# Projecting batches 1 to 7 inside the attention loop of a transformer block, one batch ahead, through one spare PSUM bank

**Profiler page.** One profiled execution on the slowest core, in us unless ns is written; L12 is line 12 of the kernel. 1 busy time (PEld: TensorE's weight loads), 2 busy tenths in 40 slices (PEclk: granted clock), 3 DMA queues, 4 the chain that ended last, 5 costly groups with the idle time before them and its releaser, 6 DMA issues. The chain is left out here.

```text
span 6778.8 us, 129462 instructions
## 1 busy us (share of the span) xinstructions
PE 6051.7 (89%) x48633; PEld 4286.8 (63%) x48633; DVE 5773.9 (85%) x4253; ACT 5874.9 (87%) x5994; POOL 83.2 (1%) x209
## 2 busy tenths in 40 slices
PE   7799999999999999999999999999999999956665
PEld 4566666666666666666666666666666666635555
DVE  6499889988999889988998899889988888867775
ACT  1399999999999999999999999999999999942222
POOL 0000000000000000000000000000000000000000
PEclk8899999999999999999999999999999999977777
DMA  7522112221222112211221122112221111122220
GB/s 276 214 78 78 55 46 71 77 61 46 63 79 65 49 55 80 71 48 53 75 81 46 49 76 77 56 45 69 80 60 46 46 48 48 46 68 59 60 60 22
DMA packets 461279, 471.21 MB, mean 70 GB/s; under 512 B 163508, under 2 KB 343636, under 8 KB 457000
## 3 DMA queue, kind: packets, MB, share of 16 engines
q1 hardware_dynamic: 455208, 456.62, 21.9%
q0 software_dynamic: 5376, 5.30, 0.3%
HBM read 291.45 MB, written 170.20 MB: 68 GB/s over the span
## 5 line engine op out<-in xcount | busy, mean ns | idle before, releaser
L693 ACT ACTIVATE a_wave<-a_ps_turn 128x1024 f32<-128x1024 f32 x5120 | 4915.1, 1376 | 55.3 <-DMA vs_d<-p_v_tot 41.5
L705 DVE SCALAR_TENSOR_TENSOR a_weight<-a_wave,a_head_c,a_weight 128x2048 f32<-128x2048 f32 x1536 | 3613.1, 2352 | 81.6 <-ACT a_wave L693 0.5
L629 PE MATMUL a_ps_turn<-a_q_r,a_k_r 64*128 64x512 f32 x20480 | 3368.0, 397 | 324.6 <-ACT a_wave L693 303.7
L629 PE MATMUL a_ps_turn<-a_q_r,a_rounder 64*128 64x512 f32 x20480 | 3224.6, 391 | 5.4 <-issue 5.4
L629 PEld LDWEIGHTS a_ps_turn<-a_q_r,a_k_r 64*128 64x128 f32 x20480 | 1943.1, 184 | 1543.9 <-ACT a_wave L693 862.9
L629 PEld LDWEIGHTS a_ps_turn<-a_q_r,a_rounder 64*128 64x128 f32 x20480 | 1964.1, 185 | 229.8 <-issue 9.5
L705 DVE SCALAR_TENSOR_TENSOR a_weight<-a_wave,a_head_c 128x2048 f32<-128x2048 f32 x512 | 1203.3, 2350 | 533.5 <-ACT a_wave L693 533.5
L687 ACT ACTIVATE a_weight<-a_weight,a_head_c 128x2048 f32<-128x2048 f32 x512 | 1190.2, 2325 | 34.6 <-issue 29.3
L649 PE MATMUL a_ps_out<-a_weight,a_v_r 128*32 128x512 f32 x4096 | 546.4, 605 | 8.5 <-ACT a_weight L687 6.8
L649 PEld LDWEIGHTS a_ps_out<-a_weight,a_v_r 128*32 128x32 f32 x4096 | 80.6, 108 | 193.7 <-issue 183.0
L1038 PE MATMUL Bk<-ident,logits 128*127 128x128 f32 x128 | 30.2, 431 | 124.5 <-ACT logits L1125 124.5
(11 more groups left out here) (240 smaller groups left out, 2049.2 us busy)
## 6 DMA issues: line engine op xcount, KB each, us to landing
a_q_r<-qs_d SPq DMA_DIRECT2D x256, 320.0 KB
qs_d<-a_q_hl SPq DMA_DIRECT2D x224, 320.0 KB, 4.5
a_k_r<-k_d SPq DMA_DIRECT2D x512, 128.0 KB
a_q_r<-qs_d SPq DMA_DIRECT2D x256, 160.0 KB
k_d<-p_k_hl SPq DMA_DIRECT2D x8, 4096.0 KB, 14.9
a_k_r<-k_d SPq DMA_DIRECT2D x512, 64.0 KB
o_d<-a_out SPq DMA_DIRECT2D x512, 34.0 KB
num<-o_d SPq DMA_DIRECT2D x32, 512.0 KB
```

The source lines that it names most:

```text
L629: last = nc.tensor.matmul(ps_turn[slot_of(r, s, f)][:, half, :], exact(w(rows[half])), exact(q_r[rows[half], k, f, :]), start=(i == 0), st ...
L693: nc.scalar.activation(wave[:, s // 2 % 2, f, s % 2, :], ps_turn[slot_of(r, s, f)][:].rearrange("p a b -> p (a b)"), ACT.Sin, scale=TURN_I ...
L705: return v.scalar_tensor_tensor(both(weight[:, i, :, :]), both(wave[:, i % 2, f, :, :]), head_c[:, k, f:f + 1], to, ALU.mult, ALU.add)
```

**Starting point.**

| | us |
|---|---|
| median of 3 runs (6781.31 to 6786.8) | 6783.4 |
| span of the profiled execution, first to last instruction | 6778.8 |
| PE busy | 6051.7 |
| DVE busy | 5773.9 |
| ACT busy | 5874.9 |
| POOL busy | 83.2 |

**Reference program.**

```python
q = (x @ Wq.T + bq).reshape(B, L, H, hd).transpose(0, 2, 1, 3)   # B=8, L=1024, H=16, hd=16
k = (x @ Wk.T + bk).reshape(B, L, H, hd).transpose(0, 2, 1, 3)
v = (x @ Wv.T + bv).reshape(B, L, H, hd).transpose(0, 2, 1, 3)
sim = jnp.einsum('bhid,bhjd->bhij', q, k) / jnp.sqrt(hd) / temp
for fi, freq in enumerate([31.0, 37.0, 41.0, 43.0, 47.0]):
    scores = scores + alpha[:, fi] * jnp.sin(TWO_PI * sim / freq + phi[:, fi])
w = jax.nn.sigmoid(scores)
w = w / (jnp.sum(w, axis=-1, keepdims=True) + 1e-10)
out = jnp.einsum('bhij,bhjd->bhid', w, v)
```

**Modification.**

`project_qkv` becomes `project_first`, which works on batch 0 alone. Its weights, biases, identity and the next x move into `Shared`. Within it k and q are handled in two halves of 128 features, the first half is stored and the first head's operands are loaded from it, and the second half is stored behind these loads. Its v is stored in two pieces.

The other batches are projected during the attention on the batch before, in sixteen rounds through the free bank `ps_work`: four rounds that transpose x (head 1, one behind each odd tile), four for q (heads 2 to 5), four for k (heads 6 to 9) and four for v (heads 10 to 13). A round of q, k or v is cut into two pieces, one behind tile 1 and one behind tile 3. DVE takes each result out of `ps_work`: x in heads 1 and 2, q, k and v ahead of pair 2 of their head. It also adds beta to x (head 3), sums x (heads 4 and 5, half each) and splits k (heads 7 to 10). `split_q` moves from heads 1 to 8 to heads 4 to 11 and reads q from SBUF, so that `q_d` and its stores and fetches are gone. SP stores k in four pieces of 1 MB, v in four pieces and x in one, and loads the x after next in head 14.

PE and ACT loop over batches of 16 heads now (six iterations). 640 fills of a batch don't divide by three, so the last fill of a batch takes slot 1 and two fills at the edge of a batch wait for one sine more. The first sine of each tile goes straight into `weight`, and ACT instead of DVE waits until the ring's slot is free; the first of DVE's four additions works in place.

The core of the diff, with the round's functions on PE and DVE:

```diff
-        def heads_in_turn(eng, body):
-
-            for g in range(8):
-                body(g, g % 2, g % 3)
-            with eng.Fori(1, HEADS // 6 - 1, 1) as six:
-                for j in range(2, 8):
-                    body(6 * six + j, j % 2, j % 3)
...
+                def turn_x(b, n):
+
+                    pe.wait_ge(x_next, 16 * (b + 1))
+                    wait_pos(pe, work_free, ROUNDS * b + n)
+                    for t in range(4):
+                        last = nc.tensor.transpose(ps_work[:, t * P:(t + 1) * P],
+                                                   x_in[:, n // KC * 4 + t, n % KC * P:(n % KC + 1) * P], ident[:])
+                    last.then_inc(work_done, 1)
+
+                def project(b, w, n, c):
+
+                    if c == 0:
+                        pe.wait_ge(work_free, ROUNDS * b + 4 + 4 * w + n)
+                    ins = nc.tensor.matmul(ps_work[:], w_t[:, w, c, n % KC * P:(n % KC + 1) * P], x_t[:, c, halved(n // KC)],
+                                           start=(c == 0), stop=(c == KC - 1))
+                    if c == KC - 1:
+                        ins.then_inc(work_done, 1)
...
+                                pe.wait_ge(sines, NF * n + f + 1 + (i + SLOTS in (FILLS - 1, FILLS + 1)))
...
+                        if ahead(b) and j == TURN_HEAD and s % 2 == 1:
+                            turn_x(b, s // 2)
+                        if ahead(b) and Q_HEAD <= j < K_HEAD and s in (1, 3):
+                            project(b, 0, j - Q_HEAD, s // 2)
+                        if ahead(b) and K_HEAD <= j < V_HEAD and s in (1, 3):
+                            project(b, 1, j - K_HEAD, s // 2)
+                        if ahead(b) and V_HEAD <= j < V_HEAD + 4 and s in (1, 3):
+                            project_v(b, j - V_HEAD, s // 2)
...
+                                wait_pos(act, weighted, p - RING + 1)
...
+                    if j == TURN_HEAD and i > 0:
+                        draw_x(b, i - 1)
...
+                    if j in (4, 5) and i == 0:
+                        dve.wait_ge(work_free, ROUNDS * b + 4)
+                        v.tensor_reduce(x_sum[:, j - 4, bass.ds(b + 1, 1)], x_t[:, j - 4, :], AX.X, ALU.add).then_inc(x_summed, 1)
+                    if Q_HEAD <= j < K_HEAD and i == 2:
+                        draw_q(b, j - Q_HEAD)
+                    if K_HEAD <= j < V_HEAD and i == 2:
+                        draw_k(b, j - K_HEAD)
+                    if K_HEAD < j <= V_HEAD and i == 0:
+                        split_k(b, j - K_HEAD - 1)
+                    if K_HEAD < j <= V_HEAD and i == 2:
+                        turn_k(b, j - K_HEAD - 1)
+                    if V_HEAD <= j < V_HEAD + 4 and i == 2:
+                        draw_v(b, j - V_HEAD)
```

More of the change, by code:

```diff
@@ L94, in __init__ @@
         self.cleared, self.const_ready = sem("a_cleared"), sem("const_ready")
[L95 to L101, removed]
+        self.x_next, self.x_kept, self.x_summed = sem("x_next"), sem("x_kept"), sem("x_summed")
+        self.k_kept, self.v_kept = sem("k_kept"), sem("v_kept")
     def load_qk(self, sp, g, k, b, j, qs_d, k_d, ph_d):
@@ L181, in _ @@
[L181 to L206, removed]
@@ L325, in _, with project @@
+                def project(n, m, out, done):
+                    for half in range(2):
+                        for c in range(KC):
+                            last = nc.tensor.matmul(out[:, 2 * m + half, :], w_t[:, n, c, m * P:(m + 1) * P],
+                                                    x_t[:, c, half * HALF:(half + 1) * HALF], start=(c == 0), stop=(c == KC - 1))
+                    last.then_inc(done, 1)
                 for m in range(KC):
+                    project(0, m, hi, q_summed)
+                    project(1, m, lo, k_summed)
@@ L450, in _ @@
-                last.then_inc(tot_ready, 1)
+                        v.scalar_tensor_tensor(q_hl[:, f, 1, :].bitcast(F32R), whole, rate[:, m, f:f + 1],
+                                               q_hl[:, f, 0, :], ALU.mult, ALU.subtract).then_inc(q_split, 1)
+                dve.wait_ge(rate_in, 32)
+                draw_q(0)
+                split_k(0)
+                split_q(0)
+                draw_q(1)
+                split_k(1)
+                dve.wait_ge(v_summed, 1)
+                for n in range(4):
+                    last = v.tensor_tensor(v_sb[:, 2 * n:2 * n + 2, :], hi[:, n, :].rearrange("p (a b) -> p a b", a=2),
+                                           sh.bv_row[:].unsqueeze(1).broadcast_to([P, 2, D]), ALU.add)
@@ L602, in _, with batches @@
+                def batches(body):
+                    for j in range(H):
+                        body(0, j)
+                    with sp.Fori(1, B - 2, 1) as b:
+                        for j in range(H):
+                            body(b, j)
+                    for b in (B - 2, B - 1):
+                        for j in range(H):
+                            body(b, j)
+                    body(B, 0)
+                batches(body)
                 for k in range(2):
                     sp.wait_ge(stored[k], 32 * HEADS)
+                sp.wait_ge(x_kept, 16 * B)
@@ L722, in body @@
                     for i in range(PAIRS):
-                        if i in (1, 3) and 1 <= j <= H // 2 and (not isinstance(b, int) or b < B - 1):
-                            split_q(b, 2 * j - 2 + i // 2)
+                        if ahead(b):
+                            next_batch(b, j, i)
+                        if isinstance(b, int) and b == B - 1 and (j, i) == (1, 2):
+                            dve.wait_ge(tot_done, 1)
+                            for m in range(KC):
+                                last = v.tensor_scalar(v_tot[:, m, :], ps_work[:, m * B:(m + 1) * B], sh.bv_tot[:, m:m + 1], None, ALU.add)
+                            last.then_inc(tot_ready, 1)
                         n, p = g * U + 2 * i + 1, g * PAIRS + i
-                        if i == 2 and after(g):
+                        if i == 2 and after(b, j):
                             dve.wait_ge(weighted, PAIRS * g)
```

480 lines of the change are left out of this document (246 added, 234 removed).

**Forecast.** Attention was taken to be as long as ACT's sines and tanh. From the 6778.8 us span, - 191 - 34.4 + 16 + 3 + 3 + 4 gave 6579.4; plus 4.6 for the median, 6584, range 6550 to 6610 (0.66).

**Effect.** The edit saved 2.8% of the run time.

The changed kernel takes 6594.5 us (median of 4 runs, 6593.54 to 6598.64), the kernel before beside it 6785.0: a ratio of 0.9723 with a 95% interval of 0.9709 to 0.9736. The forecast was 6584, ten less, with the result inside its range. The profiled execution spans 6596.9 us, 181.9 less than before.

What follows compares the result with a forecast made beforehand.

Steps and rivals of the forecast that it cites:

- First stage, -191: Before the attention: following batch 0 through the new order, first sine at about 107 instead of 298.0 us, gaining 191 us.
- The bounds of 95 to 125: First sine in us: 95 if loads don't hold back stores, 125 if everything issues at a busy queue's slower rate.
- Loop edges, -34.4: PE's and ACT's loop: 18 edges of 2.64 us (47.6) become five over batches (13.2), gaining 34.4 us.
- The rival in which a longer body costs three times as much: PE's and ACT's loop edges cost three times as much, 13.2 becomes 40 us: total 6611 us; chance 0.05.
- PE's pieces, +3: 168 projection pieces on PE, 1.08 us each, mostly hidden by filled slots: cost 3 us, up to 12.
- it was to be wrong if ACT waits for PE at every pair 1 and 2: Sign of failure in the attention; ACT's waits for PE were expected under 20 us.
- The rival on PE: PE becomes the bound at the pieces if a switch drains 0.3 us, not 0.1: 59 us instead of 3, 6640; chance 0.10.
- DVE's lateness, +16: Attention: DVE's 22 us added work per batch makes ACT wait 2.3 us in each of seven batches, 16 us.
- my lower bound's reason: DVE's lateness could cost 0: operations overlap by some 0.05 us each, which the recursion feels 20 times.
- Batch edges, +3: Waits at a batch's edge start one fill a sine later: ACT waits 0.1 to 0.4 us, seven times, 3 us.
- Clock, +4: PE's clock can fall where ACT waits and PE idles: four falls of 1.1 us, 4 us (0 to 30).
- the slower rival: PE's clock falls to 1.2 GHz at each of 168 pieces, costing 235 us: 6819 us; chance 0.04.

Runs made afterwards that it cites:

- experiments 5 and 8: 5: kernel after, first-stage transfers reordered, 6590.7 us. 8: plus four pieces, DVE spread, no PE/ACT loop, 6550.6 us; two further orders, 6552.7 and 6546.1 us.
- experiment 3: Kernel before with PE's and ACT's loop over twelve heads rather than six: 6755.4 us.
- experiment 4: Kernel after with PE's and ACT's attention streams written out for all eight batches, no loop on these two: 6582.0 us.
- experiment 2: Kernel after with each matmul of the pieces of q and k done twice, v's pieces as before: 6684.6 us.
- experiment 6: Kernel after with each round of q, k and v cut into four pieces of half the columns, except round 0 of a batch: 6569.1 us.
- experiment 1: Kernel after with every q, k and v piece multiplying only 64 columns (v 2 x 32) rather than 512, same places, waits and weights: 6568.6 us.
- experiment 9: Kernel with four pieces per round (6569.1 us), DVE's stream written out for all eight batches instead of a loop: 6596.6 us.
- experiment 5: Kernel after with the first stage's transfers in another order, nothing computed differently: 6590.7 us.

**Why the prediction was right, and where it wasn't.**

The total was right within 10.5 us, since its largest term was; that it came so close is in part luck. Like for like, on the profiled span, it missed by 17.5 us (6579.4 against 6596.9): 7.9 in the first stage, 7.1 in the attention and 2.5 behind it. The 4.6 us that I added for the median over the profiled span came out as -2.4, since the profiled run was the slowest of four. And within the attention PE was priced 25.6 too low, DVE 14 and the clock 4 too high, which nearly cancelled.

- **First stage, -191: measured -183.1.** The times up to 44 us held. v came at 55.0 as forecast. SP was busy with the 24 small DMAs to 39.1 (38 forecast), so that k's first store was issued at 39.6, though its half was ready at 33.2. The loads began at 60.26, 3 us later than forecast, and took 22.4 us (22). The term mis-sized most is the last 8 MB: from their first issue (82.75) to the last landing (112.5) they took 29.8 us, not 23. From there to the first sine it was 2.3 us, not 5. The orders tried in experiments 5 and 8 were worth at most 7 us; that the rest is bytes and small packets in a row is argued. The bounds of 95 to 125 held, the lower one in no order that I tried.
- **Loop edges, -34.4: measured -35.7.** Five steps of 2.87 us (14.4), with 0.49 of each the late fill, so an edge is 2.4 us and the five are 11.9, against 47.6 before; experiment 3 gave 2.64 for a body twice as long and experiment 4 nothing without the loop. The rival in which a longer body costs three times as much is out.
- **PE's pieces, +3: measured +28.6.** This is the step that failed, and by the prediction's own sign: it was to be wrong if ACT waits for PE at every pair 1 and 2, and the view above has 94 such waits for 168 pieces, where these pairs grew. The piece was sized right: 1.05 us from its start to the next fill, 1.08 forecast, and so was the fill's lateness, 0.50 (1954.15 - 1953.65) against 0.53. The free lateness was not. I set it at 0.91 us, two sines of 0.917 less a fill of 0.92. The timeline of the kernel after, at the first piece of a head:

```profile
1952.38 1.27 ACT L693 ACTIVATE a_weight<-a_ps_turn 128x1024 f32<-128x1024 f32 x1
...
1953.10 1.13 PE L617 MATMUL a_ps_work<-a_x_t,a_w_t 128*128 128x512 f32 x2
...
1953.28 4.05 ACT L693 ACTIVATE a_wave<-a_ps_turn 128x1024 f32<-128x1024 f32 x4
...
1954.15 0.50 PE L581 MATMUL a_ps_turn<-a_q_r,a_k_r 64*128 64x512 f32 x2
```

  A sine holds its slot for 1.27 us (1952.38 to 1953.65), though the next one starts after 0.90. A fill reaches its sine 1.24 us after it starts (experiment 2), not 0.92. The slot free at 1953.65 is wanted again at 1953.28 + 2 x 0.917 = 1955.11, so the fill may start by 1953.87: 0.22 us late is free, not 0.91. It started at 1954.15, 0.28 past that, and the pair was 0.24 us longer. The second piece costs 0.31. After them the pairs are 10.93 and 10.92, 0.2 back in two. In sum 0.34 a head. The rival on PE had the mechanism, "PE becomes the bound at the pieces", and the wrong reason: no switch drains for 0.3 us. Twice the columns added 0.86 us (experiment 2), so that of a piece's 1.05 us some 0.2 are left for its two switches, the 0.1 each of the forecast. Experiment 6 nearly doubled the switches and gained 25 us. The Trainium skill's rule in TensorEngine Tiling (Array Packing), Key Properties, that a change of tiling mode drains TensorE, may hold; two switches with a short piece between them take at most 0.57 us together here (1944.76 to 1945.33 in experiment 1, where the fill was waiting for its slot until 1945.28), and cost nothing.
- **DVE's lateness, +16: measured +2.0,** all in batch 0. The operations were sized right, and my lower bound's reason, an overlap that the recursion feels, decided: four sums take 9.42 us from start to start, so a pair of 11.04 leaves 1.62 us and not 1.53, and the operations between them pack to 7.16 us a head (two splits of q at 2.12, draw, turn and copy 1.86, split of k 1.06), not 7.34. The lateness grows by 7.16 - 6.48 = 0.68 a head in heads 7 to 10, not 1.22, and stops 0.45 us short of the limit (experiment 6). In straight code 1.41 us are left, it grows by 1.5, and ACT waits: batch 0 alone had such code. In the kernel after PE's loss hid more than half of even that, by stretching the heads: 2.0 us against 4.4 in experiment 6.
- **Batch edges, +3: measured 7 x 0.49 = 3.4** (experiment 4). **Clock, +4: measured 0.** The granted clock is 1.00 over the attention, in the pairs with pieces and at the batch edges too, so the slower rival is out. In the kernel before it fell to 1.2 GHz behind nine of the 18 edges, for 3.4 us each (once 6.8), and these nine steps are 1.3 us longer on average than the other nine (47.5 against 46.2).
- The terms so measured make -35.7 + 3.4 + 28.6 + 2.0 = -1.7 for the attention, where the trace has -1.3.

**What to carry to other kernels.**

Add up the work of each engine per period of the pipeline, not only its idle time before one instruction: a piece of 1.05 us did not fit where PE had 0.5 us over per pair, and the same work in halves fitted for nothing. Lateness that a ring of buffers forgives is counted from when a slot is really free to when the data is really readable (0.22 us here, not 0.91). And take the loop away from engines that wait at its edge (1.7 to 2.6 us each here), but time an engine that is nearly full in both forms: DVE was slower without it.

**What the hardware showed that I had not expected.**

- DVE issues the same instructions 0.05 us apart more in straight code than in a loop: 9.63 against 9.42 us for four, 27.5 us in the kernel's time (experiment 9). On PE and ACT straight code cost nothing.
- A turn back to a loop's start costs PE and ACT together 2.64 us on average at six heads and at twelve. At sixteen it was 2.4 in the kernel after, 2.1 with short pieces and 1.7 with doubled or with four pieces (steps of 46.3 to 46.6), so it isn't a constant; no run shows what moves it.
- POOL's copy of five numbers takes 0.19 us in most heads, and up to 2.35 us in others, 1.5 to 2.2 where DVE runs late (1944.57 and 1988.74 in experiment 1). It reads like waiting for something that DVE holds; nobody waits for the copy, and I didn't test it.
- An issue on SP took about three times as long behind 1 MB stores: 8.84 us for four loads in experiment 5, against 2.63 and 3.53 in the kernel after.
